# Relative rows padded to 511 columns in DRAM, head sums turned by transposes and added on VectorE, the SyncE order changed

**Profile.** The page is one execution under the profiler, slowest core; times in us unless marked ns, Lnnn a source line. Parts: engine busy times, 40 slices in busy tenths (PEclk is TensorE's granted clock), DMA queues, the critical chain, the costliest instruction groups (busy, mean ns, idle before and its releaser), DMA issues. The chain is left out here.

```text
span 1574.0 us, 23743 instructions
## 1 busy us (share of the span) xinstructions
PE 1361.2 (86%) x7927; PEld 770.1 (49%) x7927; DVE 1097.8 (70%) x1964; ACT 959.5 (61%) x1792; POOL 610.5 (39%) x527
## 2 busy tenths in 40 slices
PE   6868898868889858999986389999999999998597
PEld 5334444324444444555554145545454555544596
DVE  1799999589999735565646577777776777771433
ACT  3877777587777425545534356666665666665353
POOL 1288887059888301000003233333333333320263
PEclk8869999969999979999997579999998999999698
DMA  2055553025555000000002765665665565630574
GB/s 62 5 171 193 190 183 121 15 87 193 182 186 187 28 20 12 1 1 1 1 1 77 249 199 179 190 185 177 194 195 164 188 196 174 186 98 1 160 215 147
DMA packets 122179, 197.25 MB, mean 125 GB/s; under 512 B 16371, under 2 KB 91488, under 8 KB 121931
## 3 DMA queue, kind: packets, MB, share of 16 engines
q1 hardware_dynamic: 120363, 192.64, 38.0%
q0 software_dynamic: 1696, 3.09, 0.9%
HBM read 152.99 MB, written 42.30 MB: 124 GB/s over the span
## 5 line engine op out<-in xcount | busy, mean ns | idle before, releaser
L1656 ACT ACTIVATE l_probT<-ps 128x1024 f32<-128x1024 f32 x256 | 260.6, 1021 | 104.3 <-PE ps L1520 103.2
L390 POOL TENSOR_TENSOR m_flat<-m_du,m_brow 128x1024 f32<-128x1024 f32 x128 | 302.5, 2373 | 47.7 <-DVE m_hs L710 44.1
L710 DVE TENSOR_TENSOR_SCAN m_hs<-ps,m_flat 128x1024 f32<-128x1024 f32 x128 | 292.0, 2282 | 0.0
L1430 POOL TENSOR_TENSOR l_band<-l_band,l_rel 128x512 f32<-128x512 f32 x64 | 67.0, 1047 | 348.5 <-DMA l_band<-rel_rows 348.5
L1763 DVE TENSOR_REDUCE l_seen<-ps 128x1 f32<-128x128 f32 (+2 forms) x192 | 119.6, 623 | 104.3 <-PE ps L1491 104.3
L620 ACT ACTIVATE ps<-m_delta,m_rate 128x1024 f32<-128x1024 f32 x128 | 143.3, 1120 | 78.9 <-DVE m_hs L710 78.3
L630 ACT ACTIVATE m_turned<-ps,m_c_cols 128x128 f32<-128x128 f32 x512 | 144.0, 362 | 13.5 <-PE ps L481 13.0
L1765 DVE TENSOR_REDUCE l_seen<-ps 128x1 f32<-128x768 f32 (+2 forms) x192 | 118.6, 618 | 40.6 <-PE ps L1491 31.9
L493 PE MATMUL ps<-m_work,ident 128*128 128x512 f32 x256 | 145.6, 651 | 0.0
L1531 PE MATMUL ps<-l_probT,l_vhead 128*32 128x512 f32 x1024 | 138.1, 612 | 5.4 <-ACT l_probT L1656 1.3
L1769 DVE CUSTOM_DVE_ANT_0 l_junk<-ps,l_band 128x384 f32<-128x384 f32 (+1 forms) x256 | 131.8, 515 | 0.0
(11 more groups left out here) (279 smaller groups left out, 2563.0 us busy)
## 6 DMA issues: line engine op xcount, KB each, us to landing
m_brow<-b_rows SPq DMA_DIRECT2D x128, 512.0 KB, 3.7
l_band<-rel_rows SPq DMA_DIRECT2D x64, 768.0 KB, 5.6
rel_rows<-l_rel SPq DMA_DIRECT2D x64, 514.0 KB, 6.0
e_w<-in_w SPq DMA_DIRECT2D x23, 512.0 KB, 4.8
qk_parts<-l_band SPq DMA_DIRECT2D x18, 256.0 KB, 4.6
l_qs<-qk_parts SPq DMA_DIRECT2D x96, 48.0 KB
l_kl<-qk_parts SPq DMA_DIRECT2D x96, 48.0 KB
l_kr<-qk_parts SPq DMA_DIRECT2D x96, 48.0 KB
```

The costliest lines, as they stand in the source:

```text
L390: pool.tensor_tensor(drive[:, g % RING, :], du[:, m, b * SEQ:(b + 1) * SEQ], brow[:, g % RING, :], ALU.mult)\
L710: dve.tensor_tensor_scan(hs[:, g % 3, :], ps[:, pair:pair + 2, :].rearrange("p a t -> p (a t)"), drive[:, g % RING, :], 0.0, ALU.mult, ALU ...
L1656: act.activation(probT[:, t % NPB, :].rearrange("p (c t) -> p c t", t=CH), ps[:, bank:bank + 2, :], ACT.Exp)\
```

**Old kernel.**

| | before |
|---|---|
| time, median of 3 (us) | 1578.92 (1578.31 to 1582.41) |
| profiled execution, its own time / its span (us) | 1575.77 / 1574.0 |
| PE busy | 1361.2 us, 86% |
| DVE busy | 1097.8 us, 70% |
| ACT busy | 959.5 us, 61% |
| POOL busy | 610.5 us, 39% |
| DMA moved | 197.25 MB, mean 125 GB/s |
| `rel_rows<-l_rel`, half a head | x64, 514.0 KB each, 6.0 us to landing |
| `l_band<-rel_rows`, half a head | x64, 768.0 KB each, 5.6 us to landing |

**Reference program.**

```python
def _L1_attn_ref(x, Wqkv, bqkv, Wr, br):
    h, w = 16, 128
    hd, scale = d // h, math.sqrt(d / h)
    q, k, v = jnp.split((x @ Wqkv.T + bqkv).reshape(b, s, h, 3 * hd), 3, axis=-1)
    ...
    content = jnp.einsum('bhik,bhjk->bhij', q, k) / scale
    idx = jnp.arange(s)
    offsets = jnp.clip(idx[None, :] - idx[:, None], -w, w) + w
    rp = jnp.einsum('bhik,rk->bhir', q, Wr) + br
    pos = jnp.take_along_axis(rp, jnp.broadcast_to(offsets, (b, h, s, s)), axis=-1)
    attn = jax.nn.softmax(content + pos, axis=-1)
    return jnp.einsum('bhij,bhjk->bhik', attn, v).transpose(0, 2, 1, 3).reshape(b, s, d)
```

**Change tried.** The relative rows get 127 columns of padding on either side: zeros on the left, set once, and the last relative value repeated on the right, written for each half head by a GpSimd copy (`pad`) ahead of the store. A row is now 511 floats, and the skewed load steps by 510 from column 127 on. A band then needs no trimming, and the borders between `kl` and `kr` move by one block (`edge`, `cut`). `turn_out` makes four plain transposes in place of four matmuls with `fold`, and VectorE copies the odd tiles' sums out of PSUM and adds them to the even ones. Bank 6 is free again after that addition (`folded`) and not after the division (`normed`). On SyncE `load_q` goes ahead of `load_keys`, and `load_max` ahead of the second half's `load_band`. On VectorE the last two steps of the split of the maxima stand behind `normalise`.

```diff
--- before.py
+++ after.py
@@ -1155,6 +1155,8 @@
 NG = NB * H1
 WIN = 128
 NREL = 2 * WIN + 1
+PAD = P - 1
+RW = NREL + 2 * PAD
 NP3 = 3
 STACK = NP3 * NP3 * HD
 BIAS_ROWS = slice(STACK, STACK + NP3)
@@ -1188,7 +1190,7 @@
         HALF = NT_B // 2
         slots = (NQ, NSL, NSL)
         stack = [sb(n, [KALL, slots[a], SEQ], BF16) for a, n in enumerate(("qs", "kl", "kr"))]
-        rel = sb("rel", [P, 2, NT_B, NREL])
+        rel = sb("rel", [P, 2, NT_B, RW])
         NPB = 4
         BAND = NT_B * 3 * P
         store = sb("band", [P, NSL * BAND])
@@ -1222,19 +1224,18 @@
 
         VW = 32
         vhead = sb("vhead", [P, 2, NT_B, VW])
-        fold = sb("fold", [P, 2 * VW])
+        odd, total = sb("odd", [P, NT_B, HD + 1]), sb("total", [P, NT_B, HD + 1])
         outT = sb("outT", [P, CH])
-        inside = sb("inside", [P, P])
-        inside_set = sem("inside")
-        fold_set = sem("fold")
+        vhead_set, rel_padded = sem("vhead"), sem("rel_padded")
+        folded = sem("folded")
         rows_set, q_rows_set, lowest_set = sem("rows_set"), sem("q_rows_set"), sem("lowest")
         keys_loaded, q_loaded = [sem(f"keys{s}") for s in range(NSL)], [sem(f"q{s}") for s in range(3)]
         band_loaded = [[sem(f"band{s}{x}") for x in "ab"] for s in range(2)]
-        rel_ready, rel_copied, rel_stored, band_step, band_ready = (sem(x) for x in ("rel", "relc", "rels", "bstep", "bready"))
+        rel_ready, rel_copied, rel_stored = (sem(x) for x in ("rel", "relc", "rels"))
         s1_ready, maxed, dstep = sem("s1"), sem("maxed"), sem("dstep")
         n_turned, n_copied, n_loaded = sem("n_turned"), sem("n_copied"), sem("n_loaded")
         s2_ready, expd, weighed = sem("s2"), sem("expd"), sem("weighed")
-        inverted, normed = sem("inverted"), sem("normed")
+        inverted = sem("inverted")
         v_placed, out_copied, o_turned = sem("v_placed"), sem("out_copied"), sem("o_turned")
         block = st.enter_context(nc.Block())
 
@@ -1293,7 +1294,7 @@
             def store_rel(g, x):
 
                 own = slice(x * HALF, (x + 1) * HALF)
-                sp.wait_ge(rel_copied, NT_B * g + (x + 1) * HALF + 1)
+                sp.wait_ge(rel_padded, 2 * g + x + 2)
                 if g >= 2:
                     sp.wait_ge(band_loaded[g % 2][x], 16 * (g // 2))
                 sp.dma_start(dram["rel"][g % 2, own].rearrange("t (p r) -> p t r", p=P), rel[:, g % 2, own, :])\
@@ -1303,7 +1304,7 @@
 
                 own = slice(x * HALF, (x + 1) * HALF)
                 flat = dram["rel"][g % 2, own]
-                skewed = bass.AP(flat.tensor, flat.offset, [[2 * P, P], [P * NREL, HALF], [1, 3 * P]])
+                skewed = bass.AP(flat.tensor, flat.offset + PAD, [[RW - 1, P], [P * RW, HALF], [1, 3 * P]])
                 sp.wait_ge(rel_stored, 16 * stores)
                 if g >= NSL:
                     sp.wait_ge(s2_ready, NT_B * (g - NSL) + (HALF + 1, NT_B)[x])
@@ -1372,12 +1373,14 @@
                     store_rel(g + 3, 1)
                     if g:
                         sp.wait_ge(s2_ready, NT_B * g)
-                    load_keys(g + 3)
-                    load_band(g + 3, 1, 2 * g + 8)
                 if live(5):
                     load_q(g + 5)
+                if live(3):
+                    load_keys(g + 3)
                 if live(1):
                     load_max(g + 1)
+                if live(3):
+                    load_band(g + 3, 1, 2 * g + 8)
                 if live(4):
                     store_rel(g + 4, 0)
                     load_band(g + 4, 0, 2 * g + 9)
@@ -1392,17 +1395,10 @@
                 .then_inc(ones_stored, 16)
             for kind, tiles in ((1, slice(0, 2)), (2, slice(NT_B - 2, NT_B))):
                 pool.memset(seen[:, kind, tiles], LOWEST).then_inc(lowest_set, 1)
-            pool.memset(inside[:, :], 1.0).then_inc(inside_set, 1)
-            pool.wait_ge(inside_set, 1)
-            pool.affine_select(out=inside[:, :], in_=inside[:, :], compare_op=ALU.is_ge, fill=0.0, base=0,
-                               pattern=[[-1, P]], channel_multiplier=1).then_inc(inside_set, 1)
-            pool.wait_ge(inside_set, 2)
-            pool.sem_inc(band_ready, 4)
-            pool.memset(vhead[:, :, :, :], 0.0).then_inc(inside_set, 1)
-            pool.wait_ge(inside_set, 3)
-            pool.memset(vhead[:, :, :, HD:HD + 1], 1.0).then_inc(inside_set, 1)
-            pool.wait_ge(inside_set, 4)
-            pool.tensor_tensor(fold[:, :], T["ident"][:, 0:2 * VW], T["ident"][:, 2 * VW:4 * VW], ALU.add).then_inc(fold_set, 1)
+            pool.memset(rel[:, :, :, 0:PAD], 0.0).then_inc(rel_padded, 1)
+            pool.memset(vhead[:, :, :, :], 0.0).then_inc(vhead_set, 1)
+            pool.wait_ge(vhead_set, 1)
+            pool.memset(vhead[:, :, :, HD:HD + 1], 1.0).then_inc(vhead_set, 1)
 
             pool.wait_ge(tstep, 11)
             pool.dma_start(dram["table"].rearrange("k r n -> r k n"), tpart[:, :, :]).then_inc(table_stored, 16)
@@ -1422,32 +1418,26 @@
                     pool.wait_ge(weighed, NT_B * g - NT_B)
                 pool.tensor_copy(vhead[:, s2, :, 0:HD].unsqueeze(2), v[:, :, g:g + 1, :]).then_inc(v_placed, 1)
 
-            def trim(g, x):
+            def pad(g, x):
 
                 own = slice(x * HALF, (x + 1) * HALF)
-                last, first = band[:, g % NSL, own, 2 * P:3 * P], band[:, g % NSL, own, 0:P]
-                pool.wait_ge(band_loaded[g % 2][x], 16 * (g // 2) + 16)
-                pool.tensor_tensor(last, last, rel[:, g % 2, own, NREL - 1:NREL].broadcast_to([P, HALF, P]), ALU.subtract)\
-                    .then_inc(band_step, 1)
-                pool.affine_select(out=first, in_=first, compare_op=ALU.is_ge, fill=0.0, base=0,
-                                   pattern=[[0, HALF], [1, P]], channel_multiplier=-1).then_inc(band_step, 1)
-                pool.wait_ge(band_step, 2 * (2 * g + x) + 1)
-                pool.tensor_tensor(last, last, inside[:, :].unsqueeze(1).broadcast_to([P, HALF, P]), ALU.mult)\
-                    .then_inc(band_ready, 1)
+                pool.wait_ge(rel_copied, NT_B * g + (x + 1) * HALF + 1)
+                pool.tensor_copy(rel[:, g % 2, own, PAD + NREL:RW], rel[:, g % 2, own, PAD + NREL - 1:PAD + NREL].broadcast_to([P, HALF, PAD]))\
+                    .then_inc(rel_padded, 1)
 
             place_v(0, 0)
             for g in range(3):
                 for x in range(2):
-                    trim(g, x)
-            trim(3, 0)
+                    pad(g, x)
+            pad(3, 0)
 
             def body(g, q, live):
                 if live(1):
                     place_v(g + 1, (q + 1) % 2)
                 if live(3):
-                    trim(g + 3, 1)
+                    pad(g + 3, 1)
                 if live(4):
-                    trim(g + 4, 0)
+                    pad(g + 4, 0)
 
             stages(body)
 
@@ -1481,7 +1471,7 @@
                     pe.wait_ge(keys_loaded[g % NSL], 16 * 2 * NP3 * (g // NSL + 1))
                 pair_free(FIRST, g, t)
                 bank = pair_of(FIRST, g, t)
-                edge = (t + 1) * P
+                edge = (t + 2) * P
                 for c in range(2):
                     lo, hi = c * CH, (c + 1) * CH
                     cut = min(max(edge, lo), hi)
@@ -1508,7 +1498,7 @@
                 bank = pair_of(SECOND, g, t)
                 for c in range(2):
                     lo, hi = c * CH, (c + 1) * CH
-                    cut = min(max(t * P, lo), hi)
+                    cut = min(max((t - 1) * P, lo), hi)
                     first = True
                     for a, x0, x1 in ((KR_, lo, cut), (KL_, cut, hi)):
                         if x1 > x0:
@@ -1525,7 +1515,8 @@
 
                 if t == 0:
                     pe.wait_ge(v_placed, g + 1)
-                    pe.wait_ge(normed, g + 1)
+                    if g:
+                        pe.wait_ge(folded, 2 * g)
                 for c in range(2):
                     own = VW * (2 * (t % 2) + c)
                     mm = pe.matmul(ps[own:own + VW, 6, :], vhead[:, s2, t, :], probT[:, t % NPB, c * CH:(c + 1) * CH],
@@ -1535,7 +1526,7 @@
             def turn_out(g):
                 pe.wait_ge(out_copied, g + 1)
                 for j in range(CH // P):
-                    mm = pe.matmul(ps[:, 6, j * P:j * P + 2 * VW], outT[:, j * P:(j + 1) * P], fold[:, :], start=True, stop=True)
+                    mm = pe.transpose(ps[:, 6, j * P:(j + 1) * P], outT[:, j * P:(j + 1) * P], ident[:, :])
                 mm.then_inc(o_turned, 1)
 
             pe.wait_ge(w_loaded, 16)
@@ -1551,7 +1542,6 @@
                                    start=True, stop=True)
                     if t % 4 == 3:
                         mm.then_inc(v_ready, 1)
-            pe.wait_ge(fold_set, 1)
             pe.wait_ge(q_rows_set, 16)
             pe.wait_ge(w_stacked, 64)
             pe.wait_ge(v_copied, NCH)
@@ -1626,9 +1616,9 @@
 
             def copy_rel(g, k, s2):
```

(43 more changed lines are left out.)

**Predicted.** The prediction took TensorE, 96.57 us busy in 100, to bound the steady relative attention; 1579 - 12 (turn) - 6 (maxima's transfer) + 4 (stage start) = 1565 us, range 1554 to 1577.

**Outcome.** Run time went up by 10.3%.

| | before | after |
|---|---|---|
| time, median (us) | 1578.62 | 1742.32 (1739.1 to 1745.65) |
| profiled execution, its own time / its span (us) | 1575.77 / 1574.0 | 1742.32 / 1740.6 |
| PE busy | 1361.2 us, 86% | 1417.2 us, 81% |
| DVE busy | 1097.8 us, 70% | 1115.7 us, 64% |
| POOL busy | 610.5 us, 39% | 468.5 us, 27% |

The changed kernel takes 1.1034 times as long (95% interval 1.1008 to 1.106). Of the 166.6 us between the spans, 153.8 lie in the steady part of the relative attention, 4.96 us in each head, and 17 at the stage's start; some 4 us were gained ahead of the stage, where nothing was changed.

The account below looks back on a forecast made before the run.

Parts of the forecast that it names:

- The failed step: Steady part: relative rows grow about 1 MB a head; transfer engines, at share 0.62 and 186 GB/s, should take this.
- The start of the stage: Stage start: about 2 MB more ahead of the keys, 7 us, less near 3 for the first band's missing trim: 4 us cost.
- The maxima's transfer: End of a head: the small transfer, issued ahead of the 768 KB band load, gives back about 6 of 8.5 us.
- The turn by transposes: Turn of a head's sums on TensorE: four transposes save near 0.4 us a head, 12 us over 32 heads.
- VectorE's added work: Steady part: small additions on VectorE, 73.10 us busy in 100, are worth almost nothing.
- The trimming: Steady part: the trimming that goes from GpSimd, 35.56 us busy in 100, is worth almost nothing.
- The way to the other side: Shared queues slowed by larger stores and skewed reads: 0.6 us a head over the saving, about 1585 us; chance of slower 0.09.

**Why the prediction was wrong.**

The forecast was 1565 us, a gain; the kernel took 1742.32 us where the one before took 1578.62, a loss of 10.3%.

**The main cause.** The padded rows double the stores of relative values, from 514 to 1022 KB for half a head, and SyncE waits for each store to land before it issues the load of its band and anything behind it. A store landed after 10.6 us and not 6.0, there are two per head in one in-order queue, and a head went from 16.30 to 21.26 us: 154 of the 167 us between the two profiles. Two runs show both halves of this. With the padding left out of the stores of all heads but two, everything else kept (the bands are then wrong at their edges), the kernel took 1618.12 us. With all the bytes kept and only the band loads issued a round later, so that SyncE waited 0.6 us for stores in 450 us of the stage and not 264.3, it took 1631.5 us.

**The failed step: that the steady part would take 1 MB more a head for nothing, because the transfer engines were at a share of 0.62.** I read the average share of the transfer engines as room. Here it wasn't, because the issuer stands waiting in order: the engines ran nearly dry while SyncE waited for a store (between 1182 and 1183 us of the changed kernel they moved 18 GB/s). Their mean busy time per head rose from 9.8 to 14.7 us, 4.9 us, and the head from 16.30 to 21.26 us, nearly all of it one to one; their mean idle time, 6.5 and 6.6 us, stayed. What should have been read is SyncE's queue in the kernel before: a round of 16.9 us, with 7.0 and 6.0 us from the issue of a store to the load of its band, and only 0.7 us a head in which it waited for ScalarE, the sole slack. Spans that grow from 7.0 and 6.0 us to 10.7 and 10.2 can't hide in 0.7. They grew by 7.9 us in sum, but the changed order moves 3 us of issuing, queries and maxima, into them, so that the round grew by 5 us. The Trainium skill, page "DMA: Bandwidth & Descriptors", section "Anatomy of one DMA — SWDGE (gpsimd) path", puts about 2 us of a transfer down to setup and completion, mostly the receipt of the last write; that section is on transfers issued from GpSimd, these are SyncE's. The trace of the changed kernel agrees in size: the last packets of the store's size (512 B to 2 KB) are over by 1181.5 us, and SyncE goes on at 1183.72. The Trainium skill, page "DMA: Bandwidth & Descriptors", section "Rules for kernel authors", says to issue a transfer early, compute, and wait on its semaphore late. Issuing each band load a round after its store is such a late wait, and with the padded rows it gave back 111 us; with rows of 257 and the rest of the change it cost 24 us.

**The start of the stage: +4 us forecast, +17 measured.** The direction was right, and TensorE's wait for keys there went from 10.8 to 20.4 us; the size was wrong. I counted 2 MB at the mean rate of 284 GB/s in front of the keys, less 3 us for a trim. But here too band loads wait for stores to land: the three pairs of band loads followed their stores by 11.2, 17.8 and 13.7 us, where it had been 6.8, 9.8 and 10.3.

**The maxima's transfer: -6 us forecast.** It was moved ahead of one band load, but onto a queue whose round was now 5 us longer. TensorE's wait for it between 900 and 1500 us rose from 8.5 to 92.6 us. That is where SyncE's loss reaches TensorE. With these waits the granted clock was lower too: it was, in the windows from 1000 to 1400 us, 0.81 to 0.86 where it had been 0.95 to 1.00, and the transposes of the turn took 393 ns each in this kernel and 286 in the one with rows of 257 and the rest of the change.

**The turn by transposes: -12 us forecast.** On TensorE the term was right: 0.65 us a head against 1.09, 14 us over 32 heads. It didn't reach the end. With the rows of 257 kept and all the rest of the change made, the kernel took 0.9992 times as long as before (0.9969 to 1.0014). There TensorE's saving, and the vanished wait for the maxima, were replaced by 22.6 us of waits for VectorE, whose small operations beside GpSimd's trimming had lengthened: a subtraction of 8 elements a partition took 538 ns on average and not 189, and VectorE was busy 83 of 100 us and not 73. So the step that counted VectorE's added work as worth almost nothing missed as well. Whether VectorE alone takes the whole gain isn't shown: with each band load a round later on top of this the kernel was slower still, 1597.31 us.

**The trimming: forecast to be worth almost nothing, not tested by itself.** In the kernel before, nothing bears against this: between 950 and 1400 us no engine is seen waiting for a trim, and GpSimd itself waits 288.9 us for bands. With rows of 257 and the rest of the change it no longer holds, as the trims run beside VectorE's small operations and lengthen them.

**The order of transfers.** With the padding kept and SyncE's old order put back the kernel took 1725.99 us, 16 us less. So with the padded stores the new order, too, was a small loss and not a gain.

**The way to the other side** was that larger stores and skewed reads slow the shared queues, so that keys, bands or maxima land late in each head; it was priced at 0.6 us a head over the saving, 1585 us. Its direction was right; at 5 us a head its price was too low by a factor of eight, because it was guessed and not worked out from SyncE's round.

**What stays open:** with the padding and each band load a round later the kernel is still 54 us over the one before. Between the two profiled executions 18.5 us lie at the stage's start and 37.4 in the heads. Part of it comes with the padded layout itself (with stores of the old size it cost 0.81 us a head); between 950 and 1400 us 24.4 us of waits for the maxima are left as well, against 6.8 before. What the pitch, the offset of the reads and the bytes each take of this wasn't measured.

**What to carry to other kernels.**

Before adding bytes to a transfer, follow one round of the queue that issues it: what stands behind a wait for landing, and how much of the round is waiting for compute. That waiting is the only slack; a low share of the transfer engines is none while the issuer waits in order. If a round trip through DRAM must grow, try its load a round later than its store: here that gave back 111 of 164 us with the long stores, and cost 24 us with the short ones, for a reason that stays open.

And a saving on the busiest engine counts only if the next one, here VectorE beside a busy GpSimd, has more slack than the saving: read its chain at the point where the stages meet.

**What the runs showed of the hardware that was not expected.**

- The time to landing of a store of one size varied with the order of the transfers and the pitch of its rows: 514 KB took 6.0 us in the kernel before, 6.9 with the new order, 8.0 in rows of the padded pitch, and 5.2 with each band load a round later and rows of 257; the 1022 KB took 9.7 to 11.4 us.
- In the changed kernel a transfer of 6 KB, issued at 1180.74 us, released TensorE at 1190.02, issued behind nine transfers of 48 KB and a store of 1022 KB. Between 1182 and 1183 us only 10 packets moved, nine of them of 2 KB or more (the size of the queries' and keys' rows), at 18 GB/s and a share of 0.2. So a small transfer can be late by microseconds while the transfer engines are mostly idle; what held it isn't shown.
- A subtraction of 8 elements a partition on VectorE took 167 ns on average where GpSimd trimmed nothing, and up to 1215 ns beside GpSimd's operations on 512 elements a partition.
